# Expert weights applied behind the down-projection, row by row, and one down product for the two shared experts

## The chip, the cores and the metric

The kernel runs on one core of one Trainium2 chip. Its time is the device time of one launch in microseconds (us), as the median of several runs; fewer is better. The engines that compute here are TensorE (PE in the profile; PEld is its weight load), VectorE (DVE), ScalarE (ACT) and GpSimd (POOL). Each works through its own instructions in order; they meet at semaphores.

## The reference, cut to what matters

Four recurrent layers (time mix and channel mix) and one cross-attention come first. The change touches only the last part, a mixture of experts that is run twice (C = 2 rounds) over 4096 tokens of width 128, with E = 6 experts of which two are picked per token, and NS = 2 shared experts:

```python
for j in range(C):
    residual = xf
    gate = (xf @ router_W[j] + router_b[j]) / TEMP
    biased = gate + gate_bias[j]
    _, ids = jax.lax.top_k(biased, TOPK)
    sel = (ids[:, :, None] == jnp.arange(E)[None, None, :]).any(axis=1)
    weights = jax.nn.softmax(jnp.where(sel, gate, -jnp.inf), axis=-1)
    h = jnp.einsum('nh,ehi->eni', xf, exp_Wup) + exp_bup[:, None, :]
    h = jax.nn.silu(jnp.einsum('eni,eij->enj', h, exp_Wg) + exp_bg[:, None, :]) * h
    eo = jnp.einsum('eni,eih->enh', h, exp_Wdown) + exp_bdown[:, None, :]
    combined = jnp.einsum('ne,enh->nh', weights, eo)
    s = (xf @ share_Wup + share_bup).reshape(-1, NS, I)
    s = jax.nn.silu(s @ share_Wg + share_bg) * s
    share_out = (s @ share_Wdown + share_bdown).sum(axis=1)
    y = residual + combined + share_out
    y = y * jax.lax.rsqrt(jnp.mean(y * y, axis=-1, keepdims=True) + EPS) * norm_w[j]
    xf = y
```

All data is float32. Every expert is computed for every token; the weights of the experts that were not picked are zero. The two shared experts have one `share_Wdown` between them.

## The kernel before

The 32 sequences are handled in 4 passes (p = 0 to 3) of 8. A pass has two streams s of 4 sequences, 512 tokens each, and each stream has a PSUM tile `ps[s]` of four banks. The order of the instructions on each engine is written out by hand. A pass is: 9 slots of time mix and channel mix, the attention, then two rounds j of the expert part.

**The expert part.** A round has 8 units u: the shared experts 0 and 1, then the six experts. Activations lie with features on partitions and tokens along the row. For each unit and each stream there are three products. I call them up (L657, bank 0, one 128x512 product), gate (L666, bank 1, the same size) and down (L718, bank 3, four 128x128 products by `token_major`, L431 to L435, whose result has tokens on partitions). A float32 product shows as two records, so up or gate for both streams is x4 in the trace, and down for both streams is x16. ScalarE copies the up result out with its bias (`h_e`, L892) and takes the silu of the gate result (`silu_e`, L901). VectorE multiplies the two (`t_e`, L1160). `h_e`, `silu_e` and `t_e` have two buffers each, used in turn (for `t_e`: `sr` and `kf`).

**The order on TensorE** (L692 to L721): gate(0), up(1), and then a step for each u, in which come gate(u+1), down(u) and up(u+2). The down products of all units add up in bank 3.

**The expert weights.** VectorE works out the top two and the softmax from the router's scores (L1120 to L1180; the exponential is on ScalarE, L908, for which it loads another table and then loads that of silu again). The weights are split into a part rounded to float32r and a rest (L1175 to L1178), turned to rows on TensorE at u = 2 (L700) and copied to `wT` (L913). From then on one product per expert and stream (L710, the operand WSEL, a float32r product of 14 rows, one record) spreads that expert's weights over 128 partitions in bank 2, and VectorE multiplies `t_e` by it (L1185) before down(u) may start. Unit u's spreading product stands ahead of gate(u+1) on TensorE.

**The end of a round.** The weighted biases of the down products are added in bank 3 by 8 small products (L724), VectorE adds bank 3 to the residual (L1204), takes mean squares (L934 to L943), GpSimd takes the power (L409) and VectorE scales the rows (L1214). TensorE meanwhile does 16 products that nobody reads (`keep_turning`, L449), and then transposes the new `x` (L428) for round 1.

**Work for the next pass.** In the first three passes VectorE also does steps of the next pass's first layer in units 3 to 6 of each round (L1187 to L1200): in round 0 the statistics of each stream (L239) and then a normalisation of each (L251 to L258), in round 1 the statistics again and one scaling each (L1001). After round 1 TensorE goes on to key, value and receptance of the next pass (L443, L444), to 80 products that nobody reads (L734) and to `time_mixed` (L735, L433). The scan of the next pass on VectorE is L1008.

Of the kernel before, what the change touches and what calls it, by code (L numbers as in the profile page):

```python
# [19 lines left out]
P = 128  # L20
# [47 lines left out]
    "gate", "gate_max", "gate_exp", "w_split", "wT", "wT_out", "up", "h_out", "g_ready", "silu", "wb", "t_out",  # L68
    "z_part", "z_done",
# [17 lines left out]
    wb=ROUNDS * EXPERTS, next_var=2, next_rstd=2)  # L87


def past(name, p):  # L90

    return ADDED[name] * p


def network(nc, xs, ctxT, biasT, bias_rows, wl, wx, we, wrout, vec, rows, bdown, const, dup, out):
    PAIRS = out.shape[0] // (ROWS * STREAMS)
    with ExitStack() as ctx:
# [21 lines left out]
        WSEL = sb("WSEL", [WROWS, EXPERTS], F32R)  # L119
# [56 lines left out]
        whi = per_stream("whi", [P, ROWS, EXPERTS], F32R)  # L176
# [16 lines left out]
        wT = [t[0:WROWS, :] for t in hi]  # L193
# [73 lines left out]
        with nc.Block() as block:  # L267
# [38 lines left out]
            def _(dve):  # L306
# [14 lines left out]
                nc.vector.tensor_copy(WSEL[:, :], CONST[0:WROWS, P + 40:P + 40 + EXPERTS])  # L321
                nc.vector.tensor_scalar(ZTOP[:, :], VECS[:, VEC["first"]:VEC["first"] + LAYERS], -1.0, TOP,
                                        ALU.mult, ALU.add)
                for s in range(STREAMS):
                    nc.vector.memset(wts[s][:, :, 2 * EXPERTS:WROWS], 1.0)
# [35 lines left out]
        with nc.Block() as block:  # L361
# [62 lines left out]
            def _(pe):  # L424
                for p in range(PAIRS):
# [45 lines left out]
                    def value(p, s, l):  # L471
                        if p and l == 0:
                            pe.wait_ge(sig["t_out"][s], past("t_out", p))
                        shifted_product(s, l, 2, WV, 2).then_inc(sig["v_ready"][s], 1)
# [167 lines left out]
                    for j in range(ROUNDS):  # L642
# [51 lines left out]
                        for u in range(UNITS):  # L694
# [8 lines left out]
                            if u >= SHARED:  # L703
                                for s in both:
                                    if u == SHARED:
                                        pe.wait_ge(sig["wT_out"][s], past("wT_out", p) + j + 1)
                                    else:
                                        pe.wait_ge(sig["t_out"][s], past("t_out", p) + n)

                                    product(s, WSEL[:, u - SHARED:u - SHARED + 1].broadcast_to([WROWS, P]), wT[s][:, :],  # L710
                                            2).then_inc(sig["wb"][s], 1)
# [593 lines left out]
```

## Time and profile before

| | |
|---|---|
| time, median of 3 runs | 1625.05 us (1624.28 to 1627.83) |
| the profiled execution | 1631.79 us, with a span of 1630.0 us from first to last instruction |
| TensorE busy | 1446.5 us (89% of the span) |
| VectorE busy | 1054.0 us (65%) |
| ScalarE busy | 768.7 us (47%) |
| GpSimd busy | 130.3 us (8%) |
| mean granted TensorE clock | 0.971 of full speed |

The busy time of TensorE includes the products that only keep it turning. In passes 0 to 2 the expert part looks alike in the trace to a few hundredths of a microsecond, so that of pass 1, from 700 to 820 us, stands for the three. The last pass differs, since there is no next pass to work ahead for. In the timelines a row gives the start, the time from the first start to the last end of the merged instructions, the engine, the line, and in brackets how long the engine stood idle before it and what ended that.

### The profile page before, as it was taken

What the parts mean: (1) busy time and instruction counts of PE and PEld (TensorE: products, weight loads), DVE (VectorE), ACT (ScalarE), POOL (GpSimd) and SP (SyncE); (2) the same over time, 40 slices, a digit from 0 to 9 for tenths busy, and PEclk for the clock granted to TensorE, in tenths of its full rate; (3) what the DMA queues carried; (4) which work ended last, traced back from release to release, by engine and by line L of the source; (5) the groups of instructions that cost most, each with busy time, mean ns of one, the idle gap of its engine ahead of it and who ended that gap; (6) DMA issues with size and microseconds to landing.
All of it is one profiled execution on the core that took longest, in us unless ns stands there. A gap on an engine that the chain in (4) does not pass through costs nothing.

```text
span 1630.0 us, 26615 instructions
## 1 busy us (share of the span) xinstructions
PE 1446.5 (89%) x10864; PEld 1041.0 (64%) x10864; DVE 1054.0 (65%) x2813; ACT 768.7 (47%) x1166; POOL 130.3 (8%) x136
## 2 busy tenths in 40 slices
PE   1999988899999997899999999789999999878995
PEld 0766666665866775656587766565668667556553
DVE  3777764565777784456577877455667777645455
ACT  2565553525265554353435565435344555534442
POOL 3000000010100000000010000000011000000001
PEclk9999999989999998998999999999899999989998
DMA  4000000000000000000000000000000000000000
GB/s 165 1 1 0 1 27 2 1 1 1 27 1 1 1 7 21 3 1 1 1 27 1 1 1 7 21 2 0 1 1 27 1 1 1 13 2 2 1 1 13
DMA packets 13685, 15.76 MB, mean 10 GB/s; under 512 B 2158, under 2 KB 10748, under 8 KB 13436
## 3 DMA queue, kind: packets, MB, share of 16 engines
q1 hardware_dynamic: 12508, 8.82, 1.9%
q10 hardware_dynamic: 1056, 5.24, 0.9%
q8 instruction: 85, 1.39, 0.4%
q14 instruction: 36, 0.29, 0.1%
HBM read 11.97 MB, written 2.10 MB: 9 GB/s over the span
## 4 chain that ended last, share of the span: by engine, by line
PE 52%; DVE 30%; ACT 11%; issue 2%; POOL 2%; DVEq 0%; POOLq 0%
PE ps L438 16%; PE ps L433 11%; PE ps L449 7%; DVE stats L934 4%; DVE xn L954 4%; PE ps L443 4%; ACT kf L857 3%; PE ps L444 3%; ACT L778 2%; DVE sa L1036 2%; DVE sbb L1025 2%; PE ps L543 2%; PE ps L428 2%; POOL rstd L409 2%; PE ps L554 2%
## 5 line engine op out<-in xcount | busy, mean ns | idle before, releaser
L449 PE MATMUL ps<-CONST 128*128 128x128 f32 x2352 | 286.2, 281 | 0.0
L449 PEld LDWEIGHTS ps<-CONST 128*128 128x128 f32 x2352 | 280.4, 198 | 3.5 <-issue 3.4
L409 POOL TENSOR_TENSOR rstd<-veps,HALF 128x4 f32<-128x4 f32 x96 | 101.2, 1054 | 1255.6 <-DVE veps L946 1007.5
L745 ACT ACTIVATE hp<-ps,VECS 128x512 f32<-128x512 f32 x64 | 49.3, 777 | 269.6 <-PE ps L428 269.6
L438 PE MATMUL ps<-mr,WE 128*128 128x512 f32 x256 | 123.5, 602 | 6.2 <-ACT mr L882 6.2
L986 DVE TENSOR_REDUCE smax<-ps 128x16 f32<-128x2048 f32 x32 | 73.3, 2291 | 82.1 <-PE ps L520 82.1
L438 PE MATMUL ps<-mk,W 128*128 128x512 f32 x256 | 121.7, 620 | 4.6 <-DVE mk L969 4.6
L433 PE MATMUL ps<-W,kf 128*128 128x128 f32 x1024 | 125.2, 275 | 0.0
L433 PEld LDWEIGHTS ps<-W,kf 128*128 128x128 f32 x1024 | 119.5, 192 | 3.0 <-issue 3.0
L954 DVE TENSOR_SCALAR xn<-x,mvar,rstd 128x128 f32<-128x128 f32 x320 | 86.7, 343 | 40.3 <-POOL rstd L409 39.5
L443 PE MATMUL ps<-hp,W 128*128 128x512 f32 x192 | 102.8, 617 | 2.6 <-ACT hp L745 2.6
L444 PE MATMUL ps<-hp,WREST 128*128 128x512 f32 x192 | 98.9, 597 | 0.0
L438 PEld LDWEIGHTS ps<-mk,W 128*128 128x128 f32 x256 | 50.7, 200 | 68.3 <-issue 62.8
L857 ACT ACTIVATE kf<-ps,kbias 128x2048 f32<-128x2048 f32 x32 | 63.0, 1967 | 54.4 <-PE ps L543 54.4
L934 DVE BATCH_NORM_STATS2 stats<-x 128x6 f32<-128x128 f32 x384 | 83.8, 281 | 3.3
L554 PE MATMUL ps<-kf,vz 128*32 128x128 f32 x1024 | 53.2, 280 | 35.7 <-ACT kf L857 35.7
L433 PEld LDWEIGHTS ps<-WE,kf 128*128 128x128 f32 x512 | 63.7, 197 | 21.8 <-issue 11.5
L428 PE MATMUL ps<-CONST,xn 128*128 128x128 f32 x288 | 48.2, 292 | 31.0 <-DVE xn L954 31.0
L799 ACT ACTIVATE kf<-ps 128x512 f32<-128x512 f32 x128 | 69.2, 589 | 9.6 <-PE ps L438 9.1
L433 PEld LDWEIGHTS ps<-WE,sr 128*128 128x128 f32 x512 | 61.6, 192 | 18.4 <-issue 12.0
L1185 DVE TENSOR_TENSOR sr<-sr,ps 128x512 f32<-128x512 f32 x48 | 30.9, 684 | 65.2 <-PE ps L438 65.2
L803 ACT ACTIVATE kf<-kf 128x512 f32<-128x512 f32 x128 | 72.9, 620 | 0.0
(169 smaller groups left out, 2547.8 us busy)
## 6 DMA issues: line engine op xcount, KB each, us to landing
W<-wl ACTq DMA_DIRECT2D x4, 832.0 KB, 5.5
x<-xs SPq DMA_DIRECT2D x8, 256.0 KB, 3.5
ctxs<-ctxT SPq DMA_DIRECT2D x8, 256.0 KB, 3.1
kf<-bias_rows SPq DMA_DIRECT2D x8, 256.0 KB, 2.8
out<-xn SPq DMA_DIRECT2D x8, 256.0 KB, 2.4
WE<-we ACTq DMA_DIRECT2D x1, 1536.0 KB, 9.2
ROWB<-rows SPq DMA_DIRECT2D x1, 268.0 KB, 5.5
kf<-wx ACTq DMA_DIRECT2D x1, 192.0 KB, 7.6
```

What stands on the lines that cost most here:

```text
L409: nc.gpsimd.tensor_tensor(rstd[s][:, :], veps[s][:, :], HALF[:, :], ALU.pow).then_inc(sig["rstd"][s], 1)
L428: last = nc.tensor.transpose(ps[s][:, bank, b * P:(b + 1) * P], src[s][:, b, :], IDENT)
L433: last = nc.tensor.matmul(ps[s][:, bank, b * P:(b + 1) * P], src[:, b * P:(b + 1) * P], w, start=first and b == 0, stop=stop, skip_group_c ...
L438: return nc.tensor.matmul(ps[s][:, bank, :], w, src, start=start, stop=stop)
L443: nc.tensor.matmul(into, W[:, LAYER_W * l + which, :], inner(hp[s]), start=True, stop=False)
L444: return nc.tensor.matmul(into, WREST[:, l, i, :], before(hp[s]), start=False, stop=True)
L449: nc.tensor.matmul(ps[s][:, bank, 0:P], IDENT, IDENT, start=True, stop=True)
L554: nc.tensor.matmul(ps[s][SPAN * g:SPAN * (g + 1), 0, 0:P], vz[s][:, 4 * b + g, at], probs[s][:, g, t * P:(t + 1) * P], start=t == 0, stop= ...
L857: nc.scalar.activation(probs[s][:, :, :].rearrange("p a b -> p (a b)"), ps[s][:, :, :].rearrange("p a b -> p (a b)"), ACT.Exp, bias=kbias[ ...
L934: n = done(s, nc.vector.bn_stats(stats[s][:, b, :], src[s][:, b, :]))
L954: last = nc.vector.tensor_scalar(dst[s][:, b, :], src[s][:, b, :], mvar[s][:, b, 0:1], rstd[s][:, b:b + 1], ALU.subtract, ALU.mult)
L986: nc.vector.tensor_reduce(smax[s][:, :, 0:GROUPS], ps[s][:, :, :].rearrange("p g (t k) -> p g t k", k=P), AX.X, ALU.max).then_inc(sig["s_m ...
```

## The change

The expert's weight is no longer multiplied into `t_e` ahead of the down product. Each expert's down product now goes to bank 2, alone (start at each), and VectorE adds it to `x` behind it: one instruction per 128 tokens, `x = down * w + x`, with the token's weight as a scalar for each partition, since the rows have tokens on partitions (`expert_added`). So the spreading product (WSEL) and the multiplication by it are gone, and so is the float32r split of the weights; the turned weights `wT` are still made, for the weighted biases alone. `expert_added(u-1)` stands behind the multiplication of unit u on VectorE.

The shared experts: VectorE adds the second's `t_e` to the first's, and one down product of the sum goes to bank 3; step u = 0 on TensorE has no down product. The weighted biases are added in bank 3 right behind the first expert's down product (u = 2) instead of at the end of the round, and VectorE adds bank 3 to the residual there. At the end of the round VectorE waits for its own last additions and goes on to the mean squares.

```diff
@@ TensorE
-                            pe.wait_ge(sig["t_out"][s], past("t_out", p))
+                            pe.wait_ge(sig["z_added"][s], past("z_added", p))
...
-                            if u >= SHARED:
-                                for s in both:
-                                    if u == SHARED:
-                                        pe.wait_ge(sig["wT_out"][s], past("wT_out", p) + j + 1)
-                                    else:
-                                        pe.wait_ge(sig["t_out"][s], past("t_out", p) + n)
-
-                                    product(s, WSEL[:, u - SHARED:u - SHARED + 1].broadcast_to([WROWS, P]), wT[s][:, :],
-                                            2).then_inc(sig["wb"][s], 1)
...
                             for s in both:
+                                if u == 0:
+                                    break
                                 pe.wait_ge(sig["t_out"][s], past("t_out", p) + n + 1)
-                                token_major(s, t_e[s][u % 2], WE[:, 2 * UNITS + u, :], 3, u == 0, False).then_inc(
-                                    sig["z_part"][s], 1)
+                                if u < SHARED:
+                                    token_major(s, t_e[s][u % 2], WE[:, 2 * UNITS + u, :], 3, True, False).then_inc(
+                                        sig["z_part"][s], 2)
+                                    continue
+                                if u == SHARED:
+                                    pe.wait_ge(sig["wT_out"][s], past("wT_out", p) + j + 1)
+                                else:
+                                    pe.wait_ge(sig["z_added"][s],
+                                               past("z_added", p) + EXPERTS * j + u - SHARED)
+                                token_major(s, t_e[s][u % 2], WE[:, 2 * UNITS + u, :], 2).then_inc(sig["z_part"][s], 1)
+                            if u == SHARED:
+                                for s in both:
+                                    for b in range(ROWS):
+                                        last = nc.tensor.matmul(ps[s][:, 3, b * P:(b + 1) * P],
+                                                                wT[s][:, b * P:(b + 1) * P], BDOWN[:, :],
+                                                                start=False, stop=True, skip_group_check=True)
+                                    last.then_inc(sig["z_done"][s], 1)
                             if u < UNITS - 2:
                                 up(u + 2)
-                        for s in both:
-                            for b in range(ROWS):
-                                last = nc.tensor.matmul(ps[s][:, 3, b * P:(b + 1) * P],
...
@@ VectorE
+                        def expert_added(u):
+
+                            e = u - SHARED
+                            for s in both:
+                                dve.wait_ge(sig["z_part"][s], past("z_part", p) + UNITS * j + u + 1)
+                                need(s, added[s])
+                                for b in range(ROWS):
+                                    last = nc.vector.scalar_tensor_tensor(
+                                        x[s][:, b, :], ps[s][:, 2, b * P:(b + 1) * P], gt[s][:, b, e:e + 1],
+                                        x[s][:, b, :], ALU.mult, ALU.add)
+                                    if b < ROWS - 1:
+                                        added[s] = done(s, last)
+                                last.then_inc(sig["z_added"][s], 1)
...
+                                if u == 1:
+                                    need(s, done(s, mul))
+                                    mul = nc.vector.tensor_tensor(t_e[s][1], t_e[s][1], t_e[s][0], ALU.add)
+                                mul.then_inc(sig["t_out"][s], 1)
...
-                                    need(s, done(s, nc.vector.tensor_copy(whi[s][:, :, :], gt[s][:, :, :])))
-                                    n1 = done(s, nc.vector.tensor_copy(wts[s][:, :, 0:EXPERTS], whi[s][:, :, :].bitcast(F32)))
-                                    need(s, n1)
-                                    nc.vector.tensor_tensor(wts[s][:, :, EXPERTS:2 * EXPERTS], gt[s][:, :, :],
-                                                            whi[s][:, :, :].bitcast(F32), ALU.subtract).then_inc(
+                                    nc.vector.tensor_copy(wts[s][:, :, 0:EXPERTS], gt[s][:, :, :]).then_inc(
                                         sig["w_split"][s], 1)
-                            if u >= SHARED:
+                            if u == SHARED:
                                 for s in both:
-                                    need(s, halves[s])
-                                    dve.wait_ge(sig["wb"][s], past("wb", p) + EXPERTS * j + u - SHARED + 1)
-                                    nc.vector.tensor_tensor(t_e[s][u % 2], t_e[s][u % 2], ps[s][:, 2, :],
-                                                            ALU.mult).then_inc(sig["t_out"][s], 1)
+                                    dve.wait_ge(sig["z_done"][s], past("z_done", p) + j + 1)
+                                    added[s] = done(s, nc.vector.tensor_tensor(
+                                        x[s][:, :, :], (x if j else xa)[s][:, :, :],
+                                        ps[s][:, 3, :].rearrange("p (b t) -> p b t", t=P), ALU.add))
+                            if u > SHARED:
+                                expert_added(u - 1)
...
+                        expert_added(UNITS - 1)
                         for s in both:
-                            src = x if j else xa
-                            dve.wait_ge(sig["z_done"][s], past("z_done", p) + j + 1)
-                            need(s, done(s, nc.vector.tensor_tensor(
-                                x[s][:, :, :], src[s][:, :, :], ps[s][:, 3, :].rearrange("p (b t) -> p b t", t=P),
-                                ALU.add)))
+                            dve.wait_ge(sig["z_added"][s], past("z_added", p) + EXPERTS * (j + 1))
                             variances(s, x, RMS_EPS, rms=True)
```

Besides, `wT` is now a view of `qn` (float32) and not of `hi`, and a part of `wts` is set to zero once, before the passes.

## Rows read from the trace of the kernel before

**Rows 1.** The page, the chain that ended last: shares of the span.
```profile
PE 52%; DVE 30%; ACT 11%; issue 2%; POOL 2%; DVEq 0%; POOLq 0%
```

**Rows 2.** The chain in order of time: start, duration, what; round 0, steady part.
```profile
742.24 4.29 PE ps L438 x10
746.53 1.78 PE ps L433 x16
```

**Rows 3.** Timeline of one step, round 0: start, duration, engine, instruction, idle before.
```profile
731.74 0.73 PE L438 MATMUL ps<-hi,WSEL 14*128 14x512 f32 x2
732.34 1.28 DVE L1185 TENSOR_TENSOR sr<-sr,ps 128x512 f32<-128x512 f32 x2 [2.19 <-PE ps L438]
...
734.22 1.95 PE L433 MATMUL ps<-WE,sr 128*128 128x128 f32 x16
...
734.94 1.29 DVE L1160 TENSOR_TENSOR kf<-num,dh 128x512 f32<-128x512 f32 x2
```

**Rows 4.** Timeline, round 0, from the first down product to gate(4).
```profile
708.77 1.95 PE L433 MATMUL ps<-WE,sr 128*128 128x128 f32 x16
...
711.87 1.29 ACT L892 ACTIVATE mk<-ps,VECS 128x512 f32<-128x512 f32 x2
...
712.61 1.98 PE L438 MATMUL ps<-mk,WE 128*128 128x512 f32 x4 [0.18 <-ACT mk L892]
...
717.94 1.04 PE L700 MATMUL ps<-CONST,wts 128*14 128x128 f32 x8
...
726.32 1.98 PE L438 MATMUL ps<-mk,WE 128*128 128x512 f32 x4
```

**Rows 5.** Timeline of TensorE, round 1: gate(2) and gate(4).
```profile
777.54 1.99 PE L438 MATMUL ps<-mk,WE 128*128 128x512 f32 x4
...
791.24 1.12 PE L438 MATMUL ps<-mk,WE 128*128 128x512 f32 x2
```

**Rows 6.** Timeline, end of round 0, from the last down product to the transposes.
```profile
750.23 2.88 PE L433 MATMUL ps<-WE,kf 128*128 128x128 f32 x16 [1.26 <-DVE kf L1185]
...
756.75 6.08 PE L449 MATMUL ps<-CONST 128*128 128x128 f32 x32
...
759.78 2.38 DVE L1214 SCALAR_TENSOR_TENSOR x<-x,rstd,ROWB 128x128 f32<-128x128 f32 x8
...
762.67 1.04 PE L428 MATMUL ps<-CONST,x 128*128 128x128 f32 x8
```

**Rows 7.** Timeline, from the end of round 1 into the next pass.
```profile
822.75 1.23 DVE L1008 TENSOR_TENSOR_SCAN pp<-WPAD,kp 128x516 f32<-128x516 f32 x1
...
824.15 18.03 PE L449 MATMUL ps<-CONST 128*128 128x128 f32 x160
...
842.02 1.06 PE L433 MATMUL ps<-W,num 128*128 128x128 f32 x8
```

**Rows 8.** Timeline of VectorE: a normalisation ahead, and eight instructions of the new form.
```profile
745.69 1.11 DVE L251 TENSOR_SCALAR kf<-x,next_mvar,next_rstd 128x128 f32<-128x128 f32 x4
...
825.92 2.19 DVE L1214 SCALAR_TENSOR_TENSOR x<-x,rstd,ROWB 128x128 f32<-128x128 f32 x8
```

**Rows 9.** Timeline of TensorE, last pass, round 0: gate(4), and the second stream's transposes.
```profile
1523.30 1.98 PE L438 MATMUL ps<-mk,WE 128*128 128x512 f32 x4
...
1556.80 1.12 PE L428 MATMUL ps<-CONST,x 128*128 128x128 f32 x4 [0.59 <-DVE x L1214]
```

**Rows 10.** Stretches of 2 us: busy times and counts by engine, PEclk, DMA share, GB/s.
```profile
614.00:616.00 2.00, 1.04 (x2) 0.53 (x3) 1.90 (x5) 2.00 (x4) 0.00 (x0) 0.68 0.00 0
618.00:620.00 2.00, 2.00 (x5) 0.78 (x5) 0.00 (x0) 1.19 (x2) 0.00 (x0) 0.97 0.03 8
642.00:644.00 2.00, 0.12 (x4) 0.12 (x8) 1.96 (x1) 1.83 (x1) 0.00 (x0) 1.00 0.00 0
750.00:752.00 2.00, 1.77 (x12) 1.77 (x13) 0.78 (x2) 0.00 (x0) 0.00 (x0) 0.81 0.00 0
760.00:762.00 2.00, 2.00 (x14) 2.00 (x14) 1.88 (x8) 0.00 (x0) 0.99 (x1) 0.63 0.01 4
```

More of the change, by code:

```diff
@@ L66 @@
     "mT", "mT_out", "st_ready", "probs", "pv", "heads_out", "inverse", "divided", "attn",
-    "gate", "gate_max", "gate_exp", "w_split", "wT", "wT_out", "up", "h_out", "g_ready", "silu", "wb", "t_out",
-    "z_part", "z_done",
+    "gate", "gate_max", "gate_exp", "w_split", "wT", "wT_out", "up", "h_out", "g_ready", "silu", "t_out",
+    "z_part", "z_added", "z_done",
     "next_var", "next_rstd", "first_xn",
@@ L86 @@
     **{name: ROUNDS * UNITS for name in ("up", "h_out", "g_ready", "silu", "t_out", "z_part")},
-    wb=ROUNDS * EXPERTS, next_var=2, next_rstd=2)
+    z_added=ROUNDS * EXPERTS, next_var=2, next_rstd=2)
 def past(name, p):
@@ L118, in network @@
         ONES2 = sb("ONES2", [P, P], F32R)
-        WSEL = sb("WSEL", [WROWS, EXPERTS], F32R)
         NEGW = sb("NEGW", [P, LAYERS])
@@ L175, in network @@
         wts = per_stream("wts", [P, ROWS, WROWS])
-        whi = per_stream("whi", [P, ROWS, EXPERTS], F32R)
         ps = [ctx.enter_context(nc.psum_tensor(f"ps{s}", [P, 4, N], F32)) for s in range(STREAMS)]
@@ L192, in network @@
         bhi = lo
-        wT = [t[0:WROWS, :] for t in hi]
+        wT = [t[0:WROWS, :] for t in qn]
         xa = xn
@@ L320, in _ @@
                 nc.vector.tensor_copy(ONES2[:, :], CONST[:, P + 38:P + 39].broadcast_to([P, P]))
-                nc.vector.tensor_copy(WSEL[:, :], CONST[0:WROWS, P + 40:P + 40 + EXPERTS])
                 nc.vector.tensor_scalar(ZTOP[:, :], VECS[:, VEC["first"]:VEC["first"] + LAYERS], -1.0, TOP,
@@ L324, in _ @@
                 for s in range(STREAMS):
+                    nc.vector.memset(wts[s][:, :, EXPERTS:2 * EXPERTS], 0.0)
                     nc.vector.memset(wts[s][:, :, 2 * EXPERTS:WROWS], 1.0)
@@ L716, in _ @@
                             for s in both:
+                                if u == 0:
+                                    break
                                 pe.wait_ge(sig["t_out"][s], past("t_out", p) + n + 1)
-                                token_major(s, t_e[s][u % 2], WE[:, 2 * UNITS + u, :], 3, u == 0, False).then_inc(
-                                    sig["z_part"][s], 1)
+                                if u < SHARED:
[15 more added lines that the diff above has]
+                                    last.then_inc(sig["z_done"][s], 1)
                             if u < UNITS - 2:
                                 up(u + 2)
-                        for s in both:
-                            for b in range(ROWS):
-                                last = nc.tensor.matmul(ps[s][:, 3, b * P:(b + 1) * P],
-                                                        wT[s][:, b * P:(b + 1) * P].bitcast(F32), BDOWN[:, :],
-                                                        start=False, stop=True, skip_group_check=True)
-                            last.then_inc(sig["z_done"][s], 1)
                         if j < ROUNDS - 1:
@@ L925, in _ @@
                     norms = [0, 0]
-                    halves = [0, 0]
+                    added = [0, 0]
                     def need(s, n):
@@ L1160, in _ @@
                                 mul = nc.vector.tensor_tensor(t_e[s][u % 2], silu_e[s][u % 2], h_e[s][u % 2], ALU.mult)
-                                if u < SHARED:
-                                    mul.then_inc(sig["t_out"][s], 1)
-                                else:
-                                    halves[s] = done(s, mul)
+                                if u == 1:
+                                    need(s, done(s, mul))
+                                    mul = nc.vector.tensor_tensor(t_e[s][1], t_e[s][1], t_e[s][0], ALU.add)
+                                mul.then_inc(sig["t_out"][s], 1)
                             if u == 0:
```

## The prediction

> **What bounds the kernel now.** I read the chain that ended last first: TensorE holds 52% of the span, VectorE 30% [rows 1]. That is an average over stages, so I went to the expert part in order of time. In the middle of a round the chain never leaves TensorE: ten records of 4.29 us (gate x4, up x4, two spreading products) and then a down product of both streams of 1.78 us, in turns [rows 2]. A step takes 6.07 us, and in it VectorE has 1.29 us of products and 1.28 us of weighting [rows 3]. At the end of a round the weighting stands in the chain instead: down(7) waits 1.26 us for it, then come the biases, the mean squares and the scaling, while TensorE does its 32 records of filling [rows 6]. In round 1 the fillers of the next pass follow at once, and `time_mixed` starts 50.8 us after gate(4) (842.02 - 791.24) [rows 5, 7].
>
> I write every time below from the start of gate(4) of its round, because everything before it changes little.
>
> **Start of a round.** The change takes out down(0), 1.78 us on TensorE. But gate(2) doesn't wait for TensorE's own work: it starts 0.04 us after the copy of the first stream is out (711.87 and 0.7 us) [rows 4], and that copy stands on ScalarE behind two loads of tables and two silus, which stay. In round 0 gate(2) so keeps its place, and the 1.78 us become a pause: up(2) would end at about 710.5, gate(2) starts at 712.61, 2.1 us. In round 1 the copy waited for up(2), and gate(2) can come some 0.7 us earlier. The added sum of the two shared `t_e` (16 instructions of 0.69 us in all) costs nothing: it lies beside gate(2), which lasts 1.98 us, and the split's two removed instructions make room; without that cover it would cost 1.4 us a round. At u = 2 the copy of the turned weights now hides behind gate(3), but the 16 records of the biases (1.98 us at full clock) come in. Transposes 1.0, gate 1.73, down 1.78, biases 1.98, up 1.73 and a wait of 0.15 for the copy make 8.4 us from 717.94, so gate(4) at 726.3 against 726.32 now [rows 4]. I take a gain of 0.1 us in round 0 and 0.8 in round 1.
>
> **The steady steps.** Without the two spreading products (0.86 us of the 4.29) a step needs 5.21 us. They stood between up and gate and hid ScalarE's copy; now gate follows up directly and waits as in the row with 0.18 idle [rows 4]. I take 5.4 us a step and gate(7) at 16.2 us (18.2 now).
>
> **VectorE behind it.** No row has an addition from PSUM with a scalar per partition in 128 columns. The nearest is L1214, the same instruction with all operands in SBUF: eight in 2.19 us [rows 8]. Below that there is nothing to gain, since 1024 elements pass either way; above, eight that don't overlap take 8 x 0.346, 2.8 us. I take 2.19, because the 128x512 operation from PSUM and the one from SBUF last the same (1.28 and 1.29 for two) [rows 3]. So a unit costs VectorE 1.25 for the products and 2.19 for the additions, 3.4 us, less than 5.4. In passes 0 to 2 the work ahead comes on top: 1.45 us of statistics in u = 3 and 4, and in round 0 a normalisation of 2.55 us in u = 5 and 6 (1.11 and two instructions of 128x512) [rows 8]. That is 6.0 us in two steps, more than a step.
>
> The Trainium skill ("VectorE: DVE Perf Modes", section "The TRN2 errata") prices an operation from PSUM at 120 cycles and one from SBUF at 58, plus the elements. By that page the eight additions would take 0.5 us more. The two rows of 128x512 show no such difference; here the measurement decides, and the slower case is a rival below.
>
> **End of round 0, passes 0 to 2.** VectorE starts the products of u = 3 at -1.0 us, behind the residual. Its sum is then -1.0 + 2 x (3.4 + 1.45) + 2 x (3.4 + 2.55) + 3.4 = 24.0 us for the last addition of unit 6; the first stream's is at 22.9. TensorE has finished down(6) at 19.7 and waits 3.2 us in `z_added`, with down(7) and the fillers queued behind. At half clock down(7) takes 1.7 us a stream: 26.4. Last additions 27.7, two mean squares of 1.65 us 31.0, scaling 33.3. The fillers end at 32.5, so the second transposes start at 33.3; now they start at 36.8 (763.1 - 726.32) [rows 6]. Gain 3.5, with the start 3.6 us.
>
> **End of round 1, passes 0 to 2.** The work ahead is shorter, and VectorE keeps up. gate(7) 16.2, transposes of the next pass 0.44, down(6) until 20.1, additions until 21.7, down(7) 20.7 to 22.7, last additions 24.0. The biases are no longer at the end. Mean squares until 27.3, where the scan starts (31.5 now, 822.75 - 791.24) [rows 5, 7]. On TensorE key, value and receptance end at 27.9, the fillers 17.8 us later: `time_mixed` at 45.7 instead of 50.8. Gain 5.1, with the start 5.9 us. The scan's chain gains only 4.2, but it now ends before the fillers do by over a microsecond, so it just fits.
>
> **Last pass.** Nothing is done ahead. In round 0 the second transposes come at 29.5 instead of 33.5 (1556.80 - 1523.30) [rows 9]; the pause behind the fillers grows, for which I take off 0.5: 3.6 us. Round 1 gains 4.2 as the scan does above, and 0.8: 5.0 us.
>
> Sum: 3 x 3.6 + 3 x 5.9 + 3.6 + 5.0 = 37.1 us. TensorE loses 48 x 0.86 + 8 x 1.78 = 55 us of work; 11 us of the difference are the pauses before gate(2).
>
> **The clock.** These pauses have a price of their own. A pause of 1.1 us ahead of L438 at 614 us was followed by half clock (1.2 GHz), and so was the 1.26 us before down(7); one of 1.9 us at 642 us was not [rows 6, 10]. From the shares, the first stretch at half clock lasted 3.4 us (0.32 x 2 / 0.5, 2 us between, 0.03 x 2 / 0.5), the second 10.2 us (0.76 + 8 + 1.48) [rows 10]. The short one had 512-wide products behind it, the long one 128-wide ones with waits. Behind gate(2) stand 512-wide products first. So I expect eight new pauses of over 2 us, each followed by 3.4 us at half clock, in which 1.7 us of work is lost where TensorE is the bound: 13.6 us. Net gain 37.1 - 13.6 = 23.5 us: the span goes from 1630.0 to 1606.5 us. The profiled execution (1631.79) is 6.7 us above the median (1625.05), from which I take off the same amount: 1601.5 us.
>
> **Rivals.**
> - The clock holds over the pauses before gate(2), as it did at 642 us. Nothing is taken off: 1625 - 37.1 = 1588 us. For it: that row, in three of four passes. Against: all shorter pauses from 1.1 us up were followed by half clock.
> - The half clock lasts some 6.8 us, midway between the two stretches: 27.2 us off, 1615 us. Down(1), 128 wide, is near enough.
> - Additions from PSUM don't overlap: 0.58 us more per expert. In the three rounds bound by VectorE that counts for six experts, in the other five for the last two: 3 x 3.5 + 5 x 1.2 = 16 us, 1617.5 us. For it stands the page cited; against it the rows of 128x512.
> - Slower: the pause that takes down(0)'s place is followed by 10.2 us at half clock, as the one before down(7) is [rows 10]. It is one mechanism, before gate(2) in each round, with 5.1 us lost eight times: 40.8 us, more than the 37.1 gained, so 1629 us. It decides from 9.3 us a stretch. For it: down(1) and the transposes are as narrow as the work behind down(7). Against: gate(2) and up(3) are not.
> - The saving doesn't come through: TensorE waits in `z_added` in every step, because a down product and the additions behind it now take turns in one bank. Then a step keeps about 6 us, and the time is within 0.2% of now. Against: the additions of unit u-1 end at 6.2 us after the start of step u-1 (down done at 3.5, products before), and down(u) needs the bank at 7.1.
>
> **How the numbers follow.** Chances: forecast 0.43 (1601.5), clock holds 0.20 (1588), middle stretch 0.14 (1615), slow additions 0.08 (1617.5), nothing comes through 0.06, slower 0.09. The range from 1584 to 1618 takes in the first three and half of the fourth, 0.81; its lower end leaves 4 us below 1588 for waits that I rounded up. Faster by over 0.2%, about what a measurement of this kernel can tell from none: the first four, 0.85; within it 0.06; slower 0.09.
>
> **What the profile after would show.** Gate to gate in the middle of a round 5.4 us (6.07 now). L1214's form in the new line at about 0.35 us each, and eight in 2.2 us. VectorE without idle time from u = 5 on in round 0, and TensorE idle 3 us before down(7) there, under 1 us in round 1. A pause of 2.1 us before every gate(2), with a granted clock of 0.5 behind it for 3.4 us. `time_mixed` 45.7 us behind gate(4). The prediction is wrong if the steps stay at 6 us, if the pause is filled, or if the clock behind it does something else than fall briefly.

## The result, and the profile after

The changed kernel takes 1596.74 us (median of four runs, 1593.85 to 1601.44), the kernel before 1625.62 beside it. The ratio is 0.982, 95% interval 0.980 to 0.983: 28.9 us less. The profiled execution of the changed kernel took 1599.05 us with a span of 1597.3.

The page of the changed kernel first: the chain that ended last, and the group of the new additions (out<-in, count, busy time and mean ns, idle time before).

```profile
PE 48%; DVE 33%; ACT 11%; issue 3%; POOL 2%; DVEq 0%; POOLq 0%; ACTq 0%
...
L1160 DVE SCALAR_TENSOR_TENSOR x<-ps,gt,x 128x128 f32<-128x128 f32 x384 | 103.7, 342 | 4.9 <-PE ps L431 4.9
```

TensorE's share of the chain fell from 52% to 48%, VectorE's rose from 30% to 33% [rows 1]. An addition from PSUM lasts 342 ns.

TensorE's timeline in the second pass, round 0, from up(2) to the second stream's transposes (start, duration, operation, idle before and who ended it). Lines have moved by two: what was L433, L438 and L449 is L431, L436 and L447.

```profile
709.59 1.88 PE L436 MATMUL ps<-mr,WE 128*128 128x512 f32 x4
713.43 1.98 PE L436 MATMUL ps<-mk,WE 128*128 128x512 f32 x4 [1.96 <-ACT mk L892]
...
727.11 1.99 PE L436 MATMUL ps<-mk,WE 128*128 128x512 f32 x4
...
732.52 1.99 PE L436 MATMUL ps<-dh,WE 128*128 128x512 f32 x4
...
743.33 1.99 PE L436 MATMUL ps<-dh,WE 128*128 128x512 f32 x4
745.15 1.95 PE L431 MATMUL ps<-WE,sr 128*128 128x128 f32 x16
749.48 3.08 PE L431 MATMUL ps<-WE,kf 128*128 128x128 f32 x16 [2.38 <-DVE x L1160]
752.35 4.43 PE L447 MATMUL ps<-CONST 128*128 128x128 f32 x32
758.00 0.66 PE L426 MATMUL ps<-CONST,x 128*128 128x128 f32 x4 [1.22 <-DVE x L1223]
759.25 0.66 PE L426 MATMUL ps<-CONST,x 128*128 128x128 f32 x4 [0.59 <-DVE x L1223]
```

The pause before gate(2) is there, 1.96 us (0.18 before [rows 4]). From gate(4) at 727.11 to gate(5) at 732.52 is a step of 5.41 us, and gate(7) comes at 743.33. Down(7) now waits 2.38 us for the additions (1.26 before [rows 6]). The second stream's transposes start 32.1 us after gate(4).

VectorE in the same stretch, from the residual addition at u = 3 on:

```profile
724.42 0.69 DVE L1194 TENSOR_TENSOR x<-xn,ps 128x512 f32<-128x512 f32 x1 [6.42 <-PE ps L722]
725.31 0.69 DVE L1194 TENSOR_TENSOR x<-xn,ps 128x512 f32<-128x512 f32 x1 [0.21 <-PE ps L722]
725.92 1.29 DVE L1174 TENSOR_TENSOR kf<-num,dh 128x512 f32<-128x512 f32 x2
727.12 2.15 DVE L1160 SCALAR_TENSOR_TENSOR x<-ps,gt,x 128x128 f32<-128x128 f32 x8
...
748.21 2.15 DVE L1160 SCALAR_TENSOR_TENSOR x<-ps,gt,x 128x128 f32<-128x128 f32 x8
750.73 1.13 DVE L1160 SCALAR_TENSOR_TENSOR x<-ps,gt,x 128x128 f32<-128x128 f32 x4 [0.36 <-PE ps L431]
```

VectorE stands idle for 6.42 us before the residual, has no pause from there on, and ends the additions of unit 6 at 750.36. Down(7)'s first stream was let go at 749.48, down(6) ended at 747.1: a queue on VectorE, built up by the work for the next pass.

Round 1 of the same pass, both engines:

```profile
786.20 1.99 PE L436 MATMUL ps<-mk,WE 128*128 128x512 f32 x4
...
807.05 2.16 PE L431 MATMUL ps<-WE,kf 128*128 128x128 f32 x16 [0.42 <-DVE x L1160]
...
813.47 1.23 DVE L1008 TENSOR_TENSOR_SCAN pp<-WPAD,kp 128x516 f32<-128x516 f32 x1
814.20 18.03 PE L447 MATMUL ps<-CONST 128*128 128x128 f32 x160
...
832.07 1.06 PE L431 MATMUL ps<-W,num 128*128 128x128 f32 x8
```

`time_mixed` starts 45.9 us after gate(4) (832.07 - 786.20), where it took 50.8 [rows 5, 7].

The clock, in stretches of 2 us (the figure before the last two is the granted clock, 0.50 is half): behind down(7)'s wait in the second pass, and behind the third pass's pause before gate(2) at 1095 to 1097 us.

```profile
750.00:752.00 2.00, 2.00 (x13) 1.93 (x12) 1.49 (x6) 0.00 (x0) 0.00 (x0) 0.60 0.00 0
752.00:754.00 2.00, 2.00 (x12) 2.00 (x12) 1.40 (x6) 0.00 (x0) 0.00 (x0) 0.55 0.04 8
1098.00:1100.00 2.00, 2.00 (x6) 1.07 (x5) 0.72 (x2) 0.99 (x2) 0.00 (x0) 0.64 0.00 0
1100.00:1102.00 2.00, 2.00 (x12) 2.00 (x12) 0.53 (x1) 0.38 (x1) 0.00 (x0) 0.51 0.00 0
```

Both last 3.4 us ((0.40 + 0.45) x 2 / 0.5 for the first). Of the eight pauses before gate(2) this one alone was followed by half clock.

From the timelines I summed stages. Round 0 runs from a pass's first router product to the second stream's transposes for the second round, round 1 from there to the next pass's `time_mixed` (in the last pass to the end), and "rest" is all else: time mix and attention, which the change doesn't touch.

| us of the profiled span | before | after |
|---|---|---|
| round 0, four passes | 66.4, 66.4, 66.4, 63.1 | 62.0, 61.7, 63.2, 59.3 |
| round 1, four passes | 78.9, 78.9, 78.9, 73.2 | 74.4, 72.8, 72.8, 68.5 |
| expert part, sum | 572.2 | 534.7 |
| rest, sum | 1057.8 | 1062.5 |
| span | 1630.0 | 1597.3 |

The expert part is 37.5 us shorter, the rest 4.8 us longer. The rest differs from execution to execution: 1054.7 to 1064.8 us in the nine profiled executions whose attention part is as in these two kernels. Part of that lies at the very start: TensorE's first product comes 34.5 to 35.0 us in, but 37.8 to 38.3 in four of thirteen profiled executions (runs 2, 3, 7 and 11), where one 128x128 instruction of VectorE at 21 us lasted 5.2 us instead of 0.34. Before and after are alike in this (34.8 and 34.6).

### The profile page after: what moved, and what is told of

It is laid out like the page before. It is cut to its first block, busy times and chain, and to the rows that moved or that the text cites. A ratio compares the mean times of both kernels' runs of the same rounds, so it can differ in the third digit from the quotient of the medians.

```text
span 1597.3 us, 26536 instructions
## 1 busy us (share of the span) xinstructions
PE 1398.5 (88%) x10640; PEld 1008.5 (63%) x10640; DVE 1097.0 (69%) x3086; ACT 767.9 (48%) x1166; POOL 130.1 (8%) x136
## 4 chain that ended last, share of the span: by engine, by line
PE 48%; DVE 33%; ACT 11%; issue 3%; POOL 2%; DVEq 0%; POOLq 0%; ACTq 0%
PE ps L436 13%; PE ps L431 10%; PE ps L447 6%; DVE stats L934 4%; DVE xn L954 4%; PE ps L441 4%; ACT kf L857 3%; PE ps L442 3%; ACT L778 2%; POOL rstd L407 2%; DVE sa L1036 2%; PE ps L541 2%; DVE sbb L1025 2%; PE ps L552 2%; PE ps L426 2%
## 5 line engine op out<-in xcount | busy, mean ns | idle before, releaser
L447 PE MATMUL ps<-CONST 128*128 128x128 f32 x2352 | 282.6, 279 | 0.0
L447 PEld LDWEIGHTS ps<-CONST 128*128 128x128 f32 x2352 | 277.8, 196 | 2.7 <-issue 2.7
L436 PE MATMUL ps<-mr,WE 128*128 128x512 f32 x256 | 125.8, 612 | 5.5 <-ACT mr L882 5.5
L431 PE MATMUL ps<-W,kf 128*128 128x128 f32 x1024 | 125.2, 275 | 0.0
L436 PE MATMUL ps<-mk,W 128*128 128x512 f32 x256 | 120.2, 614 | 4.5 <-DVE mk L969 4.5
L431 PEld LDWEIGHTS ps<-W,kf 128*128 128x128 f32 x1024 | 119.5, 192 | 3.0 <-issue 3.0
L1160 DVE SCALAR_TENSOR_TENSOR x<-ps,gt,x 128x128 f32<-128x128 f32 x384 | 103.7, 342 | 4.9 <-PE ps L431 4.9
L436 PEld LDWEIGHTS ps<-mk,W 128*128 128x128 f32 x256 | 50.0, 197 | 67.6 <-issue 62.1
L431 PEld LDWEIGHTS ps<-WE,kf 128*128 128x128 f32 x512 | 66.1, 202 | 23.6 <-issue 23.1
L436 PE MATMUL ps<-mk,WE 128*128 128x512 f32 x128 | 63.8, 621 | 15.7 <-ACT mk L892 15.7
L431 PE MATMUL ps<-WE,kf 128*128 128x128 f32 x512 | 68.1, 289 | 10.1 <-DVE x L1160 10.1
L436 PEld LDWEIGHTS ps<-mr,WE 128*128 128x128 f32 x256 | 45.2, 194 | 46.2 <-issue 35.5
```

The costliest lines, as they stand in the source:

```text
L431: last = nc.tensor.matmul(ps[s][:, bank, b * P:(b + 1) * P], src[:, b * P:(b + 1) * P], w, start=first and b == 0, stop=stop, skip_group_c ...
L436: return nc.tensor.matmul(ps[s][:, bank, :], w, src, start=start, stop=stop)
L447: nc.tensor.matmul(ps[s][:, bank, 0:P], IDENT, IDENT, start=True, stop=True)
L1160: last = nc.vector.scalar_tensor_tensor(x[s][:, b, :], ps[s][:, 2, b * P:(b + 1) * P], gt[s][:, b, e:e + 1], x[s][:, b, :], ALU.mult, ALU.add)
```

## The experiments

All times are medians of the timed runs, with the kernel before beside them. That took 1627.8 us beside runs 1 to 4, 1627.3 beside 5 to 8, 1626.6 beside 9 and 10, 1628.8 beside 11, and 1625.6 beside the changed kernel; a comparison with the changed kernel is therefore fairer by the ratios (its own is 0.982) than by the medians. "Expert part" and "rest" are the sums of the table, of the profiled execution.

**1. The changed kernel with the two shared experts apart**

```
-  if u == 0: break                          # no down(0)
-  t_e[s][1] = t_e[s][1] + t_e[s][0]         # the sum of the two
+  down(0) and down(1) into bank 3, as in the kernel before
```

> The changed kernel with the merged shared experts undone: down(0) and down(1) as before, no sum of the two. Theory S (schedule): the product removed at u = 0 only left a pause of 2.0 us before gate(2), and the round ran on from ScalarE's copy. So this kernel costs 0 in round 0 and 0.8 us in round 1 of each pass, 3 us in all beside the changed kernel: 1600, with the pause before gate(2) gone. Theory W (work): the 1.78 us taken from TensorE count in all eight rounds, 14 us: 1611. Theory C (the pauses cost clock): without them it is no slower, or faster, 1590 to 1597.

Measured: 1598.31 us (1597.26 to 1601.87), ratio 0.982 (0.980 to 0.984). TensorE before gate(2):

```profile
704.84 1.88 PE L436 MATMUL ps<-mr,WE 128*128 128x512 f32 x4
706.90 1.98 PE L436 MATMUL ps<-mk,WE 128*128 128x512 f32 x4 [0.18 <-ACT mk L890]
```

With down(0) in its place the pause is 0.18 us, as before the change. Next to the changed kernel's 1596.74 that is 1.6 us in the medians, which the intervals can't tell from nothing, and 4.5 us in the expert parts (539.2 and 534.7); theory S had 3. Moving the weights behind the down product carries nearly all of the gain.

**2. The kernel before with the shared experts merged, and nothing else**

```
+  if u == 0: break                          # no down(0)
+  if u == 1: t_e[s][1] = t_e[s][1] + t_e[s][0]
```

> The kernel before with nothing but the shared experts merged. Theory S: 3 us less than before, 1622; weights, spreading products and end of round stay. Theory W: 14 us less, 1611. Theory C (a pause of 2 us before gate(2) brings a stretch at half clock): 10 us more than S says, 1632.

Measured: 1622.22 us (1619.09 to 1628.85), ratio 0.997 (0.995 to 0.9985); expert part 565.2 us, 7.0 less than before. The merge alone is a small gain. Theory S had 3 us: 4.0 us of the 7.0 lie in round 1 (77.8 for 78.9 in three passes, 72.5 for 73.2), the other 3.0 in round 0, where the clock no longer falls behind down(7). Its trace has two things to see: the first pause before gate(2) with the clock behind it, then down(7)'s wait in the second pass with the clock behind that.

```profile
320.83 1.72 PE L438 MATMUL ps<-mk,WE 128*128 128x512 f32 x3 [1.96 <-ACT mk L894]
...
322.00:324.00 2.00, 2.00 (x6) 1.14 (x5) 0.61 (x1) 1.24 (x2) 0.00 (x0) 0.52 0.00 0
...
753.61 2.05 PE L433 MATMUL ps<-WE,kf 128*128 128x128 f32 x16 [1.28 <-DVE kf L1190]
...
754.00:756.00 2.00, 2.00 (x18) 1.88 (x18) 0.16 (x1) 0.00 (x0) 0.00 (x0) 1.00 0.04 8
756.00:758.00 2.00, 2.00 (x18) 1.88 (x17) 1.18 (x4) 0.00 (x0) 0.00 (x0) 1.00 0.00 0
```

Half clock followed three of the eight new pauses. And the wait before down(7), followed by half clock in three of three passes before [rows 6, 10], has the same length here and full clock behind it, three times of three.

**3. The changed kernel with the pause before gate(2) filled**

```
   if u < UNITS - 2: up(u + 2)
+  if u == 0: keep_turning(0, 3, 8)          # sixteen records, 1.95 us
```

> The changed kernel with 8 products that nobody reads in the pause before gate(2), 1.8 us in each round. Theory S: gate(2) still starts with ScalarE's copy, nothing moves by more than 0.3 us a round: within 2 us of the changed kernel, 1595 to 1599. Theory C: if the pauses cost clock in some executions, this is faster by 3 to 10 us and less spread.

Measured: 1598.48 us (1595.17 to 1602.53), ratio 0.982 (0.979 to 0.984), expert part 534.0 against 534.7. No gain: theory S held, theory C didn't. That fits a trace in which one of eight pauses was followed by half clock, 1.5 us in all. The eight prices of 1.7 us that the prediction took off were not there to win.

**4. The kernel before with one spreading product a round, the first expert's weights used for all six** (so the output is another one)

```
-  if u >= SHARED: wait; product(s, WSEL[...u - SHARED...], wT[s], 2)
+  if u == SHARED: wait; product(s, WSEL[...u - SHARED...], wT[s], 2)
```

> The kernel before with the spreading product only for the first expert (the other experts are multiplied by the first's weights, so this part of the computation is left out); VectorE still does all its multiplications. 80 products of 0.43 us leave TensorE. Theory S: the steps are TensorE's alone, a step falls from 6.07 to 5.4 us in 5 steps of 8 rounds, 27 us, and at the end of a round down(7) no longer waits for a spreading product, another 0.5 each: 1594 to 1598. If VectorE bounded the steps too, the steps would stay above 5.7 us and the time above 1610.

Measured: 1590.12 us (1586.73 to 1591.69), ratio 0.976 (0.974 to 0.978), expert part 529.4 us, 42.8 less. TensorE, second pass: one step, down(7) and the fillers.

```profile
727.88 1.98 PE L438 MATMUL ps<-mk,WE 128*128 128x512 f32 x4
...
733.28 1.99 PE L438 MATMUL ps<-dh,WE 128*128 128x512 f32 x4
...
737.37 2.05 PE L433 MATMUL ps<-WE,kf 128*128 128x128 f32 x16 [0.32 <-DVE kf L1181]
...
741.33 3.84 PE L449 MATMUL ps<-CONST 128*128 128x128 f32 x32
```

Taking away the spreading products alone gives the step of 5.40 us. It gives more than the whole change (5.3 us in the expert parts), and in round 0 only: 59.5 us against 61.7 in the second pass. VectorE's weighting stays ahead of the down product, so that down(7) waits 0.32 us instead of 2.38, and the fillers behind it, at full clock, take 3.84 us instead of 4.43. The forecast of 1594 to 1598 missed that.

**5. The changed kernel with the work for the next pass moved to units 1 and 2**, into VectorE's idle 6.4 us before the residual

```
-  if u > SHARED and p < PAIRS - 1: one piece of the work ahead for one stream
+  if u in (1, 2) and p < PAIRS - 1: the same pieces, both streams, ahead of the residual
```

> The changed kernel with VectorE's work for the next pass moved from units 3 to 6 to units 1 and 2 of each round, where it stood idle for 6 us ahead of the residual. Theory S: the end of round 0 in passes 0 to 2 is bound by VectorE's additions plus this work; without it down(7) waits 0.9 us for the additions (as in the last pass), not 2.4, and the second transposes come some 4 us earlier: 3 x 4 = 12 us less than the changed kernel, 1585. If that end is set by something else (the additions alone, the clock), less than 4 us: above 1592.

Measured: 1591.59 us (1589.86 to 1592.72), ratio 0.9775 (0.976 to 0.979): less than the changed kernel by 5 us in the medians, 7 by the ratios and 6.4 in the expert parts, instead of 12. Second pass, down(7) to the transposes, and the clock:

```profile
741.33 2.16 PE L431 MATMUL ps<-WE,kf 128*128 128x128 f32 x16 [0.85 <-DVE x L1160]
743.33 3.74 PE L447 MATMUL ps<-CONST 128*128 128x128 f32 x32
748.94 0.66 PE L426 MATMUL ps<-CONST,x 128*128 128x128 f32 x4 [1.87 <-DVE x L1221]
...
750.00:752.00 2.00, 1.81 (x6) 1.26 (x7) 0.14 (x1) 0.83 (x2) 0.00 (x0) 0.50 0.00 0
752.00:754.00 2.00, 2.00 (x6) 0.88 (x4) 0.00 (x0) 0.69 (x1) 0.00 (x0) 0.66 0.00 0
```

The queue was the work ahead: without it the wait is 0.85 us, and round 0 takes 59.3 us in every pass. That is 2.4 us less than 61.7, where I had expected 4. And the fillers now end earlier against VectorE's norm. The pause before the transposes grew to 1.87 us, and half clock followed it in four of four passes: round 1 takes 74.2 us here, and 72.8 where the clock held.

**6 and 7. Attention's pauses filled, in the kernel before and in the changed one**

```
   keys_and_values(1)
+  wait for sig["sig"][1]; keep_turning(1, 0, 17)
   turn_maxima(0, 0)
...
+  if not time_mix: keep_turning(c, 1, 4)     # ahead of the wait for mixed2
```

> The kernel before, its expert part untouched, with 17 products that nobody reads in TensorE's pause of 4.3 us at the start of the attention and 4 in the one of 1.1 us ahead of it, in every pass. Theory A (the attention part runs at half clock behind these pauses for a time that differs from pass to pass and from run to run, 249 to 256 us a pass): the stretches go, 1 to 6 us a pass, 4 to 20 in all: 1605 to 1621, and its runs lie closer together than 6 us. If the clock there has nothing to do with the spread, it stays at 1626 with the same spread.

> The changed kernel with the same fillers. Theory A: the difference to the one before with fillers is the expert part's alone, 35 to 38 us (the expert parts of the two profiles differ by 37.3), not 29 to 33; time 1570 to 1585. If the fillers do nothing for the clock, 1597.

Measured: 1612.47 us (1610.00 to 1617.87) for the kernel before so filled, 1584.74 us (1583.17 to 1589.14) for the changed one; ratios 0.991 (0.988 to 0.993) and 0.974 (0.972 to 0.976). The filled pause, and a pause before gate(2), in the second pass of run 7:

```profile
622.24 3.96 PE L447 MATMUL ps<-CONST 128*128 128x128 f32 x34
626.68 0.33 PE L525 MATMUL ps<-CONST,smax 128*128 128x128 f32 x1 [0.48 <-DVE smax L990]
...
705.01 2.58 PE L436 MATMUL ps<-mk,WE 128*128 128x512 f32 x4 [1.96 <-ACT mk L896]
...
706.00:708.00 2.00, 2.00 (x6) 1.11 (x5) 0.59 (x1) 1.05 (x2) 0.00 (x0) 0.57 0.04 8
708.00:710.00 2.00, 2.00 (x13) 2.00 (x12) 0.59 (x1) 0.32 (x1) 0.00 (x0) 0.58 0.00 0
```

With these pauses filled the rest falls to 1040.5 and 1047.3 us, and passes 1 to 3 agree to within 2 us (247.2 to 249.1). So the clock behind the pauses is most of what varied in these passes. It isn't all that varies: of the 6.8 us between the two runs, 3.6 are the later first product (38.3 us in run 7, 34.7 in run 6), and in run 7 half clock came twice in attention all the same, at 249 and 635 us. The forecast of run 6 that its times would lie closer together than 6 us failed: they span 7.9. I had expected the pair to show 35 us or more between them; it showed 27.7 in the medians and 27.6 in the expert parts. Here all four pauses before gate(2) of round 0 were followed by half clock, each 1.6 us (63.3 against 61.7), where the profiled execution of the changed kernel had one. And the expert part of run 6, in which nothing was changed, was 4.5 us shorter than that of the kernel before (567.7 and 572.2): behind down(7)'s wait half clock followed in two of three passes, not three (63.7 us instead of 66.4 for that round), and the last round took 71.7 us instead of 73.2.

**8. Runs 5 and 7 together**

> The changed kernel with both: the work ahead in units 1 and 2, and the fillers around the attention. If the two causes are apart, their gains add: some 12 us below the one with fillers alone, 1560 to 1573.

Measured: 1577.78 us (1576.92 to 1582.65), ratio 0.970 (0.968 to 0.972), some 5 us over the range expected. It is 7.0 us less than run 7, in the same comparison, and run 5 was 5 to 7 us less than the changed kernel: the gains do add, and the 12 us were too much. Half clock followed three of four pauses before gate(2) of round 0 (61.0 us for the round instead of 59.3) and four of four before the transposes.

**9. Run 8 with those two pauses filled too**

```
   if u < UNITS - 2: up(u + 2)
+  if u == 0: keep_turning(0, 3, 8)
...
-  if j < ROUNDS - 1: keep_turning(1, 1, 16)
+  if j < ROUNDS - 1: keep_turning(1, 1, 23)
```

> The changed kernel with the work ahead moved to units 1 and 2, the attention part's pauses filled, and two more fills: eight filling products in the pause before gate(2) of each round, and 23 instead of 16 at the end of round 0, so that TensorE turns through 1.87 us of waiting before the second transposes. Theory P (each pause that is followed by half clock costs 1.7 us, each that is not costs nothing beyond itself): the version without these two fills showed half clock behind 3 of 8 pauses before gate(2) and behind 4 of 4 before the second transposes, so 7 x 1.7 = 12 us less than its 1577.8: 1566 us, range 1564 to 1571; round 0 up to the second transposes stays at 59.3 us in every pass. Rival N (the half clock there covers work that waits for VectorE or ScalarE anyway): 1575 to 1578. Rival L (the fills end late and hold up the transposes): 1579 or more.

Measured: 1567.19 us (1566.57 to 1568.78), ratio 0.963 (0.961 to 0.9655). TensorE before gate(2), and at the end of round 0:

```profile
694.41 1.95 PE L447 MATMUL ps<-CONST 128*128 128x128 f32 x16
696.53 1.98 PE L436 MATMUL ps<-mk,WE 128*128 128x512 f32 x4 [0.18 <-ACT mk L898]
...
733.05 5.30 PE L447 MATMUL ps<-CONST 128*128 128x128 f32 x46
738.65 0.66 PE L426 MATMUL ps<-CONST,x 128*128 128x128 f32 x4 [0.30 <-DVE x L1227]
```

10.6 us less than run 8, where seven prices of 1.7 us made 12. Round 0 is 59.3 us in all four passes and round 1 72.8 in the first three. This version beats both kernels, the changed one by some 1.9% (0.963 against 0.982).

**10. The changed kernel with one of four additions for each expert and stream**

```
-  for b in range(ROWS):
+  for b in range(ROWS - 1, ROWS):
```

> The changed kernel with one of the four weighted additions for each expert and stream instead of four (work left out: three of the four 128-token blocks get no expert output). VectorE does 288 fewer instructions of 0.27 us in a row, 78 us of its 1097. Theory E (the additions are on the path only at the end of a round: the last four of stream 1 before the norm, 0.8 us in each of eight rounds, and the queue in front of down(7) of round 0, up to 2.1 us in three passes and 0.5 in the last): 6.4 + 6.8 = 13 us less, 1583 us, range 1580 to 1587, the steps stay 5.4 us. Rival V (VectorE sets the pace of the steps too): well below, 1520 to 1570, and the steps shorten. Rival O (they are off the path everywhere): 1595 to 1598.

Measured: 1579.51 us (1578.64 to 1582.3), ratio 0.971 (0.969 to 0.973). Down(7) and the fillers, second pass:

```profile
736.47 2.02 PE L431 MATMUL ps<-WE,kf 128*128 128x128 f32 x16
738.33 3.74 PE L447 MATMUL ps<-CONST 128*128 128x128 f32 x32
```

The expert part is 19.8 us shorter where I had reckoned 13. The places are as forecast: gate(4) to gate(5) stays 5.41 us (716.40 to 721.81), and round 1 of the second and third pass gains 0.8. In the first and the last pass it gains 2.4 and 3.2 us: the pause before the transposes is 1.1 us there instead of 1.6 and 1.9, and half clock no longer follows it. In round 0 the wait before down(7) is gone and with it the half clock behind it: down(7) 1.06 us shorter, fillers 0.69. Round 0 of the second pass goes from 61.7 to 57.6 us: 2.4 of waiting, 0.8 of the last additions, and the rest I put down to the clock. So the 78 us of VectorE work taken away were off the path but for the ends of rounds.

**11. The changed kernel with a longer pause before gate(2) of round 0**

```
   def up_out(u):
+      if u == 2 and j == 0:                  # for both streams, ahead of the real ones
+          silu_e[s][0] = ps[s][:, 0, :] + bias
```

> The changed kernel with ScalarE doing one more 128x512 activation of 0.59 us for each stream, both ahead of the one that gate(2) of round 0 waits for (their output is thrown away), so that the pause of 1.96 us there becomes about 3.1 us and ScalarE is 1.2 us later behind it. Theory F (whether the clock falls depends on how long TensorE has paused, and 1.96 us is on the edge): half clock behind the pause in 4 of 4 passes, each 1.7 us more; round 0 grows by 1.2 + 1.7 = 2.9 us over 61.7 where no half clock was: 64.6 us, in all 4 x 1.2 + 3 x 1.7 = 10 us over the changed kernel: 1606 to 1609 us. Rival C (the length in this range decides nothing): half clock behind none to two of the four, 5 to 8 us: 1601 to 1605.

Measured: 1606.52 us (1603.6 to 1612.68), ratio 0.987 (0.983 to 0.991). Second pass:

```profile
715.58 2.73 PE L436 MATMUL ps<-mk,WE 128*128 128x512 f32 x4 [3.12 <-ACT mk L898]
...
716.00:718.00 2.00, 2.00 (x4) 0.72 (x3) 0.00 (x0) 0.79 (x2) 0.00 (x0) 0.67 0.00 0
718.00:720.00 2.00, 2.00 (x10) 1.90 (x9) 0.00 (x0) 0.69 (x1) 0.00 (x0) 0.50 0.00 0
```

Half clock followed the pause of 3.12 us in four of four passes, and round 0 took 64.5 us, 2.8 over 61.7 (2.9 expected). That is what theory F says, but it isn't proof: 1.96 us in this place were followed by half clock 13 times of 24, and at that rate four of four come by chance once in twelve times. That length matters rests more on the pauses of 4.3 us in the table at the end.

## Why the prediction was right

The time lay in the range, 4.8 us under the forecast. Most steps held, one large term didn't, and the sum hides that. By the last of the prediction's own signs (the clock behind the pause does something else than fall briefly) its part on the clock was wrong.

- **The steady step**: 5.4 predicted, 5.41 measured. Run 4 shows the cause: the spreading products alone, taken away, give 5.40.
- **The additions from PSUM**: 2.19 us for eight taken from the row with all operands in SBUF [rows 8], 2.15 measured, 342 ns each. The Trainium skill ("VectorE: DVE Perf Modes", section "The TRN2 errata") prices an operation from PSUM above one from SBUF; an estimate from its figures, 120 and 58 cycles, puts the eight additions 0.5 us higher. The trace doesn't bear that out for this instruction, and the measurement decides. The rival built on it is out.
- **The start of a round**: a pause of 2.1 us predicted before gate(2), 1.96 measured in all eight rounds; gone in run 1.
- **Down(7) in round 0**: 3.2 us of waiting predicted, 2.38 measured. VectorE started 0.2 us earlier than I took it and let down(7) go, with the first stream's additions of unit 6 done, 22.4 us after gate(4) instead of 22.9, and down(6) ended at 20.0 instead of 19.7. The mechanism is the one named: run 5 takes the work ahead out of that queue, and the wait falls to 0.85.
- **The ends of the rounds**: transposes at 33.3 predicted, 32.1 measured; the scan at 27.3 and 27.3 (813.47 - 786.20); `time_mixed` at 45.7 and 45.9.
- **Stage by stage**: where no half clock followed the new pauses, round 0 gained 4.7 us (3.6 predicted) and round 1 6.1 (5.9 predicted); in the last pass it was 3.8 and 4.7 (3.6 and 5.0).
- **The sum before the clock**: 37.1 predicted, 37.5 in the expert parts. That is closer than the steps deserve. The 37.5 hold one fall of the clock behind the pause before gate(2), two behind those before the transposes (the kernel before has one), and a stretch at half clock behind down(7) that shrank from 10.2 us to 3.4, which the prediction had no term for.
- **The clock term failed by its frequency, not by its price.** I wrote that each of the eight new pauses would be followed by 3.4 us at half clock, losing 1.7 us. The stretch was 3.4 us, and the loss is 1.5 to 1.7 us a time (63.2 against 61.7 in the changed kernel, 61.0 against 59.3 in run 8). But it came once of eight. Over all kernels that have this pause of 1.96 us it came 13 times of 24 in round 0 and never in 28 times in round 1. By these counts the term should have been 0 to 7 us. The step that failed is "all shorter pauses from 1.1 us up were followed by half clock": I had read a few places of that trace. The trace of before has a pause of 1.14 us that ends at 221 us with full clock behind it (below). Run 3 shows the same from the other side: with the pause before gate(2) filled nothing was gained.

```profile
220.82 3.70 PE L438 MATMUL ps<-mk,W 128*128 128x512 f32 x8 [1.14 <-DVE mk L969]
220.00:222.00 2.00, 1.18 (x3) 0.68 (x4) 1.91 (x4) 2.00 (x5) 0.00 (x0) 1.00 0.00 0
222.00:224.00 2.00, 2.00 (x6) 0.83 (x5) 0.78 (x2) 1.48 (x4) 0.00 (x0) 1.00 0.00 0
```

- **What took the term's place**: 37.5 less 28.9 is 8.6 us. Of these, 4.8 is the untouched rest, longer in the profiled execution of the changed kernel; half clock behind attention's pauses went on longer there (17.1 us instead of 3.4 in the first pass). The other 3.9, rounded, is that the profiled execution of before lay 6.2 us over its median in this comparison and the one of after 2.3 over its own. I had taken those 6.7 us off as they stood; in which part a median execution is faster than the profiled one stays open, though the four runs of the changed kernel go by the clock: 1593.9 and 1594.4 us at a mean granted clock of 0.973 and 0.974, 1599.1 and 1601.4 at 0.969 and 0.967. That 8.6 us which the prediction didn't name stood where it took off 13.6 for the clock is luck, and the forecast owes its nearness to that.

Of the rivals, "the clock holds" (1588 us, 0.20) was nearest in mechanism, and the forecast nearest in time. The middle and the slower case, 6.8 and 10.2 us at half clock behind the pause, are out: no stretch there was longer than 3.4 us. That nothing comes through is out by the step of 5.41 us.

## What to carry over

A multiplication by one scalar a token belongs where tokens are the partitions, behind the down product: it replaces a spreading product by an operand, and the price moves to the next engine's queue at the end of a round. Look there at once, since work put "in idle time" elsewhere on that engine is what holds up the last product. And where a pause of TensorE may bring half clock, read every pause of its kind in the trace, count both outcomes and price the term by the share; filling pauses of 1.1 us and more, here in four places, gave another 29 us on top of a change that gave 29, with 5 to 7 of it from the reordering.

## What was new about the hardware

Counted over the thirteen profiled executions, the kernel's start left out, with TensorE at full clock when each pause began, and half clock meaning a stretch at 1.2 GHz that begins in the pause or within 6 us behind it:

| pause of TensorE | place | followed by half clock |
|---|---|---|
| 1.0 us | between attention's later values | 0 of 364 |
| 1.0 to 1.3 | before the transposes of round 1 | 2 of 22 |
| 1.14 | before attention's L436 or L438 | 12 of 36 |
| 1.27 | before down(7), old weighting | 5 of 9 |
| 1.6 to 1.9 | before the transposes of round 1 | 21 of 21 |
| 1.9 | before attention's first values | 8 of 35 |
| 1.96 | before gate(2), round 0 | 13 of 24 |
| 1.96 | before gate(2), round 1 | 0 of 28 |
| 2.4 | before down(7), additions | 13 of 15 |
| 3.1 | before gate(2), run 11 | 4 of 4 |
| 4.3 | attention's maxima | 36 of 36 |

I hadn't expected one pause of the same length and place to go both ways between executions, nor two places of 1.9 us to differ so (21 of 21 and 0 of 28). Above 3 us it was always (40 of 40). Why round 1's pause is spared isn't settled: the engine's work around it is the same kind as in round 0, and I made no run for it. Of the stretches at half clock, 67 of 127 lasted 3.4 us; behind attention's maxima, with narrow products and more pauses to follow, they went on for up to 17 us (in the changed kernel from 238 to 256 us).
